# More zero products, ten selector rows on GpSimd, later second moments and split distances in a fused deformable convolution and expert layer

## The edit

Four things change together. `FILL[2]` goes from 8 to 9 and `FILL[3]`, the zero products between the first convolution and the first image transpose, from 9 to 13. The first ten of the 18 rows of `sel_lo` are written by one GpSimd instruction, the other eight by ScalarE as before, and TensorE waits for three writers of the selectors. `input_stats(1)`, the moments of the second chunk's input, stands on VectorE behind `tap_weights(0)` and `column_weights(0)`. The five distance instructions of the first body stand at places 21, 21, 22, 22 and 23, where all five stood at 22; in the other bodies they stay together.

```diff
+SEL_POOL = 10
-ACT_FIRST = {... "conv_gelu": 14.5, "tap_exp": 18.5, "distances": 22,
+ACT_FIRST = {... "conv_gelu": 14.5, "tap_exp": 18.5, "distances": [21, 21, 22, 22, 23],
-FILL = [9, 2, 8, 9, 7, 6, 2]
+FILL = [9, 2, 9, 13, 7, 6, 2]
...
+            def selection_rows():
+
+                pool.wait_ge(s_selc, 1)
+                pool.tensor_tensor(sel_lo[:, 0:SEL_POOL, :], sel_own[:, 0:SEL_POOL].unsqueeze(2).to_broadcast([P, SEL_POOL, KC]),
+                                   coef_lo[:].unsqueeze(1).to_broadcast([P, SEL_POOL, KC]), ALU.mult).then_inc(s_sel, 1)
...
             conv_rstd(0)
+            selection_rows()
             input_rstd(1)
...
             hats(0)
+            tap_weights(0)
+            column_weights(0)
             dve.wait_ge(s_x_rest, N_X)
             input_stats(1)
-            tap_weights(0)
-            column_weights(0)
...
-            def distances(a):
-
-                act.wait_ge(s_uloc, a + 1)
-                if a > 0:
-                    act.wait_ge(s_wx, a)
-                for l in range(LOC):
-                    act.activation(dl[:, :, l], uloc[:], ACT.Abs, bias=float(1 - l)).then_inc(s_dist, 1)
+            def distance(a, l):
+
+                if l == 0:
+                    act.wait_ge(s_uloc, a + 1)
+                    if a > 0:
+                        act.wait_ge(s_wx, a)
+                act.activation(dl[:, :, l], uloc[:], ACT.Abs, bias=float(1 - l)).then_inc(s_dist, 1)
...
-                    if has_a and n == at["distances"]:
-                        distances(j + 1)
+                    if has_a:
+                        for l in range(LOC):
+                            if n == at["distances"][l]:
+                                distance(j + 1, l)
...
-            for f in range(FW):
+            for f in range(SEL_POOL, FW):
                 ins = act.activation(sel_lo[:, f, :], coef_lo[:], ACT.Copy, scale=sel_own[:, f:f + 1])
             ins.then_inc(s_sel, 1)
-            distances(0)
+            for l in range(LOC):
+                distance(0, l)
...
-            pe.wait_ge(s_sel, 2)
+            pe.wait_ge(s_sel, 3)
```

More of the change, by code:

```diff
@@ L57 @@
             "bias_product": [0, 0, 0, 0, 4.5, 4.5, 4.5, 5.5], "zeros": [19.5, 22.5, 19.5]}
-ACT_FIRST = {"pad_image": 3.5, "project_high": 7.5, "image_out": 10.5, "conv_gelu": 14.5, "tap_exp": 18.5, "distances": 22,
+ACT_FIRST = {"pad_image": 3.5, "project_high": 7.5, "image_out": 10.5, "conv_gelu": 14.5, "tap_exp": 18.5, "distances": [21, 21, 22, 22, 23],
              "samples_out": 6, "zn_out": 17, "router_exp": 8,
@@ L74 @@
 ACT_MIDDLE = {"pad_image": 0.5, "project_high": 5.5, "image_out": 11.5, "conv_gelu": 14.5, "tap_exp": 16.5,
-              "distances": 21, "samples_out": 4, "zn_out": 9.5, "router_exp": 16.5,
+              "distances": [21, 21, 21, 21, 21], "samples_out": 4, "zn_out": 9.5, "router_exp": 16.5,
               "hidden": [12.5, 12.5, 14.5, 15, 17.5, 18, 18.5, 19.5, 21.5, 22, 22.5, 23.5, 26.5, 26.5, 27.5, 28.5],
@@ L89 @@
            "half_samples_t": 48.5, "half_project_out": 50.5, "half_experts_t": 57, "half_router": 61.5, "zeros": [5.5, 11]}
-ACT_LAST = {"pad_image": 8, "project_high": 9, "image_out": 1.5, "conv_gelu": 24.5, "tap_exp": 23.5, "distances": 27.5,
+ACT_LAST = {"pad_image": 8, "project_high": 9, "image_out": 1.5, "conv_gelu": 24.5, "tap_exp": 23.5, "distances": [27.5, 27.5, 27.5, 27.5, 27.5],
             "samples_out": 3.5, "zn_out": 11.5,
```

## The computation

```
x = x + conv(layernorm(x))
conv:  x_proj = inputs @ w_in + b_in
       x1     = gelu(layernorm(depthwise_3x3(inputs) + dw_bias))
       offset = x1 @ w_off + b_off            # (B, H, W, 8 groups, 9 taps, 2)
       mask   = softmax(x1 @ w_mask + b_mask) # over the 9 taps
       samp   = bilinear samples of x_proj at pixel + tap + offset
       out    = sum over taps of samp * mask;  out @ w_out + b_out
x = x + experts(layernorm(x))
experts: the two best of 8 by a router; y_e = gelu(xe @ W1[e] + b1[e]) @ W2[e] + b2[e]
```

## Baseline

| What | before |
|---|---|
| median of 3 runs | 317.01 us (316.65 to 318.73) |
| the profiled execution's own time | 316.45 us |
| span of the profiled execution | 314.7 us |
| TensorE matmul busy | 280.6 us (89%) |
| ScalarE busy | 259.7 us (83%) |
| VectorE busy | 240.7 us (76%) |
| GpSimd busy | 119.7 us (38%) |
| chain that ended last, by engine | PE 44%, ACT 22%, DVE 15%, POOL 9%, issue 8% |

### Profiler output for the unedited kernel

The page is one execution under the profiler, slowest core; times in us unless marked ns, Lnnn a source line. Parts: engine busy times, 40 slices in busy tenths (PEclk is TensorE's granted clock), DMA queues, the critical chain, the costliest instruction groups (busy, mean ns, idle before and its releaser), DMA issues.

```text
span 314.7 us, 8541 instructions
## 1 busy us (share of the span) xinstructions
PE 280.6 (89%) x3307; PEld 181.6 (58%) x3307; DVE 240.7 (76%) x720; ACT 259.7 (83%) x505; POOL 119.7 (38%) x122
## 2 busy tenths in 40 slices
PE   7896999978799998899989998899878999998895
PEld 2462566635467764445667663355666788676562
DVE  6979869998957987769887887498958354479565
ACT  3789778898797899999797999988868899887473
POOL 5200142503552515022493504050875713569230
PEclk9969999997999999999999999999999999999999
DMA  6910000000000000000000000000000000000000
GB/s 150 296 39 0 2 2 4 0 2 0 2 3 2 3 3 0 0 2 3 2 9 13 0 2 1 2 2 1 2 19 0 3 2 2 10 1 11 0 2 17
DMA packets 7190, 4.84 MB, mean 15 GB/s; under 512 B 5090, under 2 KB 6831, under 8 KB 7087
## 3 DMA queue, kind: packets, MB, share of 16 engines
q1 hardware_dynamic: 7150, 4.31, 5.6%
HBM read 2.04 MB, written 0.52 MB: 8 GB/s over the span
## 4 chain that ended last, share of the span: by engine, by line
PE 44%; ACT 22%; DVE 15%; POOL 9%; issue 8%; DMA 1%; DVEq 0%; ACTq 0%; POOLq 0%
ACT wk L1276 5%; PE zl_ps L1522 5%; ACT wk L1271 4%; PE zh_ps L1519 4%; PE ga_ps L1553 4%; PE ga_ps L1555 3%; PE ga_ps L1554 3%; PE m_ps L1655 3%; DVE prod L855 3%; ACT dl L1257 2%; PE m_ps L1638 2%; ACT h_all L1307 2%; POOL prod L546 2%; PE m_ps L1622 2%; PE m_ps L1624 2%
## 5 line engine op out<-in xcount | busy, mean ns | idle before, releaser
L855 DVE TENSOR_TENSOR prod<-ga_ps,wx 128x480 f32<-128x480 f32 x96 | 61.9, 651 | 31.5 <-PE ga_ps L1555 30.7
L546 POOL TENSOR_TENSOR prod<-prod 128x960 f32<-128x960 f32 (+1 forms) x20 | 39.8, 1990 | 115.8 <-DVE prod L855 115.8
L1271 ACT ACTIVATE wk<-zh_ps 128x512 f16<-128x512 f32 x108 | 65.3, 605 | 22.4 <-PE zh_ps L1519 21.3
L1553 PE MATMUL ga_ps<-v_all,wk 128*128 128x80 f16 x576 | 79.8, 202 | 4.1 <-DVE prod L855 2.2
L1555 PE MATMUL ga_ps<-v_all,wk 128*128 128x80 f16 x576 | 79.8, 202 | 0.0
L1554 PE MATMUL ga_ps<-v_all,wk 128*128 128x80 f16 x576 | 79.8, 202 | 0.0
L1553 PEld LDWEIGHTS ga_ps<-v_all,wk 128*128 128x128 f16 x576 | 57.0, 99 | 17.5 <-issue 7.5
L1276 ACT ACTIVATE wk<-zl_ps 128x512 f16<-128x512 f32 x108 | 65.5, 607 | 0.0
L1554 PEld LDWEIGHTS ga_ps<-v_all,wk 128*128 128x128 f16 x576 | 57.4, 100 | 8.1 <-issue 0.3
L1555 PEld LDWEIGHTS ga_ps<-v_all,wk 128*128 128x128 f16 x576 | 57.6, 100 | 0.0
L1522 PE MATMUL zl_ps<-tab,sel_lo 128*128 128x512 f16 x108 | 41.9, 388 | 7.0 <-ACT wk L1276 4.4
(11 more groups left out here) (282 smaller groups left out, 624.4 us busy)
## 6 DMA issues: line engine op xcount, KB each, us to landing
v_all<-still SPq DMA_DIRECT2D x1, 1440.0 KB, 9.7
h_all<-in_W SPq DMA_DIRECT2D x1, 512.0 KB
w_s<-in_W SPq DMA_DIRECT2D x1, 512.0 KB
x_tok<-in_x SPq DMA_DIRECT2D x1, 384.0 KB, 6.6
out_dram<-x_tok SPq DMA_DIRECT2D x6, 64.0 KB, 2.0
w_high<-w_high SPq DMA_DIRECT2D x1, 256.0 KB, 2.9
const<-in_table SPq DMA_DIRECT2D x1, 218.0 KB, 2.7
vec<-in_vectors SPq DMA_DIRECT2D x1, 132.5 KB
```

The lines of the kernel that those rows point to most:

```text
L546: then(pool.tensor_tensor(p[:, 0:3, :], p[:, 0:3, :], p[:, 3:6, :], ALU.add))
L855: dve.tensor_tensor(prod[q % 2][:].rearrange("p k n -> p (k n)")[:, f * PB * NV:(f + 1) * PB * NV] .rearrange("p (n c l) -> p n c l", n=PB ...
L1271: act.activation(wk[n % WR][:, 0, :], zh_ps[:], ACT.Relu, scale=W_SCALE).then_inc(s_wkh, 1)
L1553: pe.matmul(to, w_h, high, start=True, stop=False)
```

## Forecast, written ahead of the run

The prediction took the kernel to be bound, where the change acts, by its serial start, with ScalarE in the chain of waits. Its terms, 2.4 - 0.4 + 0.4, gave 2.4 us less: 314.6 us, range 312.5 to 316.8.

## Timing with the edit

Change in run time: -0.48%.

The changed kernel took 314.89 us (median of 9 executions, 314.30 to 316.57); the kernel before took 317.01 us beside it (9 executions, 316.04 to 318.73). The ratio is 0.9952 with a 95% interval of 0.9932 to 0.9973, which is 0.9 to 2.2 us less. The profiled execution took 314.40 us over a span of 312.6 us, where the kernel before had 314.7 us. A median here is of all executions, and a ratio leaves out those in a slower state of the chip (two of the twelve with the zero products alone).

A forecast was written before the change was run, and what follows sets the result against it.

The forecast's parts named there:

- The selector rows on ScalarE: Serial start: with ten rows on GpSimd, ScalarE is free at about 24.1 us and distances end near 26.8, not 29.2.
- The zero products keep the clock up and make the gain whole: TensorE, from 14 to 15 us: four more products keep the clock up, features come 1.6 us earlier, full 2.4 us stand.
- the cap of 1.3 us: First table copy: it needs features ending at 27.46 us, which without another change would cap the gain near 1.3 us.
- The second moments: VectorE: column weights end about 3 us earlier, second input's norm gains only about 1 us; some 0.4 us may be lost.
- The split distances: First body: splitting the five distances breaks one 2.71 us burst and may give 0.4 us.
- The later bodies keep the gain: Bodies after the first: paced by all engines, they should keep the gain of 2.4 us.
- The way to the other side: TensorE idle around 23 to 26 us, clock falls, matmuls doubled some 5 us: about 2.5 us more than won, 319.5 us.
- the sum, 2.4 - 0.4 + 0.4: Whole kernel: 2.4 us from the start, less 0.4 at the norm, plus 0.4 from split distances, gives 2.4 us.

## Review

### Why the prediction came out as it did

The forecast was 314.6 us, 2.4 us less than before; 314.89 was measured, 2.1 us less in the medians and 1.5 us (0.9 to 2.2) by the ratio. The main cause is the ten selector rows on GpSimd. They take 2.39 us of ScalarE's work (4.39 to 2.00 us) out of the serial start, where everything waits for ScalarE. With all rows back on ScalarE and the rest of the change kept, the kernel took 316.78 us, a ratio of 1.0019 (0.9989 to 1.0048) to the kernel before. With the rows alone moved it took 313.83 us at its fastest, against 316.10, and 315.39 in the median, ratio 0.9939 (0.9912 to 0.9966).

Below, the lead is the start of ScalarE's Relu of a weight unit in the kernel before minus that in the other kernel, from one profiled execution of each; the 144 units are counted from 0.

- **The selector rows on ScalarE: right, with their size.** Said: eight rows end at about 24.1 us, the distances at 26.8, 2.4 us earlier. Measured: 24.16 and 26.88, and the first weight unit starts 2.35 us earlier. GpSimd's rows took 2.43 us and ended at 20.33, and nobody waited for them.
- **The zero products keep the clock up and make the gain whole: this step is not borne out.** Said: without them the features cap the gain near 1.3 us, with them the clock stays up. In the profiled execution the clock did stay up, and the features came 1.48 us earlier. But the fall of the clock at 18 us, which the step was built on, does not come in every execution with the old products. With TensorE busy 0.40 and 0.38 of the stretch from 14 to 15 us, against 0.40 before, two other kernels with the old nine products (the changed kernel with them put back, and the kernel before with only the rows moved) kept a granted clock of 1.00 there (full speed, 2.4 GHz), and their first units had the full lead, 2.39 and 2.40 us. With the old products in the changed kernel the fastest execution took 314.32 us, with the new ones 314.30. On the kernel before the new products alone gave a ratio of 1.0009 (0.9983 to 1.0036). The kernel before has executions without that fall too: it lasted 6.8 us, and seven of 29 executions had a mean granted clock of 0.992 or more, which leaves room for at most 5.4 us at half the clock. A median 1.1 us lower with the new products (314.89 against 316.02) may be their share or chance; the intervals overlap, and it is open. What the fall at 18 us costs once the rows are moved, the cap of 1.3 us, no profiled execution showed. The Trainium skill, page "TensorE: Matmul & The Clock Gate", Part 1, says of the clock's rise that it is "run-variable", since it depends on the phase at kernel start. These traces show the like for the fall: 0.50 in one execution, 1.00 in two, after nearly the same idle time.
- **The second moments: the norm's gain was set too large, and with it the loss too small.** Said: the norm of the second input gains 1 us and some 0.4 of the 2.4 us may be lost, since it stands ahead of the first weighing. Measured: the norm gained 0.33 us, and the lead fell by 1.22 us, from 2.35 to 1.13. The column weights ended 2.6 us earlier (35.04 to 32.43) where 3 was set. VectorE came to the norm's place 1.5 us earlier and then waited 1.18 us for GpSimd's power, which ran beside the tap weights before and now had nothing beside it. The lead was lost on TensorE: its transpose of that norm stands ahead of the fifth weight unit in program order. In the kernel before it had 1.07 us to spare behind the norm; now it waited 0.83 us. The norm's 0.33 us and those 1.07 us are nearly the 1.32 us of lead at that unit. With the moments put back ahead, the norm did not wait, and the fastest execution took 313.19 us against 314.30. This part of the change is a loss of about 1.1 us.
- **The split distances: the sign is right in the trace, open in the times.** Said: 0.4 us. The lead grew by 0.91 us around them. With the five distances at one place it grew by 0.33 us as well, so the trace gives the split 0.54 us; the medians give 0.24, less than the executions scatter. At 73 to 76 us the granted clock was 0.52 in the kernel before and 0.56 in the changed kernel with one burst, and 1.00 in the changed kernel; with the split but all rows on ScalarE it was 0.76.
- **The later bodies keep the gain: right.** The lead is 2.04 us at unit 29 and 2.03 at unit 142.
- **The way to the other side** (products done sooner, TensorE idle, the clock down while the tables and first units are made) was seen, though not in this kernel, and it cost less than was feared. In the two kernels with the new products where ScalarE still wrote all 18 rows, TensorE was left idle for 3.08 and 3.07 us, and the clock fell at about 26.2 and 26.8 us. On the kernel before, this made the first unit 0.56 us later and the next ones 0.8 us, where the prediction set a total 2.5 us above the kernel before. In the changed kernel the distances come early enough that this gap is 0.69 us.

That the sum, 2.4 - 0.4 + 0.4, came near the measured time is in part luck: two errors had opposite signs, 1.2 us lost where 0.4 was set, and 0.9 us gained where 0.4 was set.

### What to carry to other kernels

When an instruction is moved behind others on one engine, follow its result through the engines that wait for it, in their program order: a producer of a short chain (moments, power, norm, transpose) belongs in front of long independent work, so that the chain's other engines run beside that work. Moving a piece of a serial start to an idle engine paid its full length here (2.39 us moved, 2.35 us won at the first unit), because all others waited for the engine that it left, and the work behind it there (the distances) had had its input ready for 2.4 us. One profiled execution is one draw of the clock: see whether a fall of it shows in a second kernel with the same idle time, or in the mean clock of other executions, before building on it.

### What the runs showed of the hardware that was not expected

The same stretch falls to half the clock in one execution and not in another, and a fall late in the run costs more than a part of this change. Between units 106 and 118 the lead over the kernel before fell by 1.62 to 1.71 us in four profiled executions, and not at all in the changed kernel's. The four are the changed kernel with the moments put back ahead, the changed kernel with the old zero products, and the kernel before with the rows alone or the zero products alone. The granted clock was down in each of them at 225 to 235 us: 0.86 and 0.50, 0.82 and 0.84, 0.75 and 0.90, 1.00 and 0.60 in the two halves. In the first and the last it stayed down for 6.8 us, in the other two for 3.4, and the loss was about the same; why is open.

Such falls go with a good part of the 2 to 3 us by which the executions of one kernel differ. Of 29 executions of the kernel before, the seven with a mean granted clock of 0.992 or more took 316.10 to 316.22 us, the five at 0.977 took 317.79 to 317.89, and the one at 0.972 took 318.68.

GpSimd's product of two broadcast operands took 2.43 us for 640 elements a partition, 3.8 ns each; VectorE's `sel_hi`, the same kind of product, took 1.36 us for 1152, 1.2 ns each, so GpSimd is about three times slower here. The Trainium skill, page "GPSIMD Engine Reference", section 4.1, has it at about twice slower for two inputs; here the measurement decides. VectorE's `sel_hi` ran at the same time and took the same 1.36 us as without it.
